# Reordering the query and key copies, the first maxima and the beta units of an attention stage

## The diff under test

The copies of the first queries move ahead of the last two pair loads and of the copy of the key rows; the second queries go between the two key halves of group 0, and group 1's first key half comes ahead of the load of the output weights. Group 0's first eight maxima move among the value products, ahead of tiles 6 and 7, with banks of their own; the other eight follow the value products. The four beta units of group 0 move into step 0. Of each later group, three of four beta units move from its first step to the step before, and ScalarE's copy of one waits only for the weights that have read the part of `betaT` it writes.

```diff
--- before.py
+++ after.py
@@ -181,10 +181,10 @@
 
     MAX_STEPS = (3, 2, 3, 3, 3, 2)
     KEY_STEPS = (1, len(MAX_STEPS))
+    BETA_EARLY = BETA_UNITS - 1
     MEAN_STEPS = [(g + 1) * TT + (TT - 2 if g + 2 < GROUPS else 2) for g in range(GROUPS - 1)]
     for g in range(GROUPS - 1):
-        if g:
-            step_units[g * TT] += beta_units(g)
+        step_units[g * TT] += beta_units(g)[BETA_EARLY if g else 0:]
         if g + 2 < GROUPS:
             for half in range(HALVES):
                 step_units[g * TT + KEY_STEPS[half]].append(("K", g + 2, half))
@@ -193,7 +193,8 @@
             step_units[g * TT + s] = units[:1] + step_units[g * TT + s] + units[1:n]
             units = units[n:]
         step_units[g * TT + len(MAX_STEPS)] += [("maxT", g + 1, q) for q in range(QT)]
-    step_units[(GROUPS - 1) * TT] += beta_units(GROUPS - 1)
+        step_units[g * TT + TT - 1] += beta_units(g + 1)[0:BETA_EARLY]
+    step_units[(GROUPS - 1) * TT] += beta_units(GROUPS - 1)[BETA_EARLY:]
 
     STEP_SPLITS = {step: (j, range(c, c + 1)) for j, some in ((O_ITEM, (2 * TT - 1, 2 * TT, 2 * TT + 3, 2 * TT + 4)),
                                                               (GU_BASE[1], (2 * TT + 6, 2 * TT + 7, 3 * TT + 3, 3 * TT + 5)))
@@ -209,30 +210,29 @@
 
     first_max = max_units(0)
     key_order = tiles(0, 1) + [("Q", 0)] + tiles(2, 3) + [("Q", 1), ("K", 0, 0)] + value_units(0, 1, 2) + tiles(4, 5)
-    key_order += value_units(3, 4, 5) + tiles(6, 7) + [("K", 1, 0), ("K", 0, 1)] + first_max[0:4] + value_units(6) + first_max[4:8]
-    key_order += [("K", 1, 1)] + first_max[8:16] + value_units(7) + [("maxT", 0, q) for q in range(QT)] + beta_units(0)
+    key_order += value_units(3, 4) + first_max[0:4] + value_units(5) + first_max[4:8] + tiles(6, 7) + [("K", 1, 0), ("K", 0, 1)]
+    key_order += value_units(6, 7) + first_max[8:16] + [("K", 1, 1)] + [("maxT", 0, q) for q in range(QT)]
 
 
     ACT_BETWEEN = [[], [("Q", 0)], value_units(1), value_units(4)]
     ACT_PARTS = [tiles(0, 1), tiles(2, 3) + [("Q", 1), ("V split",), ("K", 0, 0)] + value_units(0),
                  value_units(2) + tiles(4, 5) + value_units(3),
-                 value_units(5) + tiles(6, 7) + [("K", 1, 0), ("K", 0, 1)] + value_units(6) + [("K", 1, 1), ("betas", 0)]
-                 + value_units(7) + beta_units(0)]
+                 value_units(5) + tiles(6, 7) + [("K", 1, 0), ("K", 0, 1)] + value_units(6, 7) + [("K", 1, 1), ("betas", 0)]]
 
 
     DVE_PARTS = [
         [("own", 0), ("own", 1), ("var", 0), ("rstd", 0), ("pair", 2), ("pair", 3)] + tiles(0, 1),
         [("own", 2), ("own", 3), ("var", 1), ("Q", 0), ("rstd", 1), ("K split",), ("own", 4), ("own", 5)] + tiles(2, 3),
         [("pair", 4), ("V split",), ("K", 0, 0), ("pair", 5), ("var", 2), ("Q", 1), ("rstd", 2), ("pair", 6), ("pair", 7)] + tiles(4, 5),
-        [("own", 6), ("own", 7), ("var", 3), ("rstd", 3)] + tiles(6, 7)]
-    DVE_LAST = [u for u in key_order[key_order.index(("K", 1, 0)):] if u[0] not in ("V", "beta")]
+        [("own", 6), ("own", 7), ("var", 3), ("rstd", 3)]]
+    DVE_LAST = [u for u in key_order[key_order.index(first_max[0]):] if u[0] != "V"]
     j = 0
     for u in key_order:
         if u[0] == "max":
-            queue(u, (3, 4, 0, 7), j)
+            queue(u, (3, 0, 7) if j < len(first_max) // HALVES else (3, 4, 0, 7), j)
             j += 1
         elif u[0] != "V":
-            queue(u, {"hT2": (0, 7), "maxT": (0, 7), "beta": (0, 7), "Q": (1, 2), "K": (1, 4) if u[1] == 0 else (1, 2)}[u[0]], u[-1])
+            queue(u, {"hT2": (0, 7) if u[1] < TT - PER else (2, 4), "maxT": (0, 7), "beta": (0, 7), "Q": (1, 2), "K": (1, 4) if u[1] == 0 else (1, 2)}[u[0]], u[-1])
     j = 0
     for s in range(STEPS):
         for u in step_units[s]:
@@ -647,7 +647,7 @@
                         sp.wait_ge(short_out[n], 16 * len(range(n, OWN, 2)))
                     sp.wait_ge(filled, 16 * 3)
                 tiles = y_rows.rearrange("(c t p) d -> t p c d", c=CHOSEN, p=P)
-                for t in range(TILES[m]):
+                for t in range(TILES[m] - (PER if m == 0 else 0)):
                     n = (0, TT)[m] + t
                     if n >= 2:
 
@@ -746,16 +746,21 @@
 
 
             rows_of = kst[STACK:MAXIMA, :, :, :].rearrange("r b h k -> r (b h) k").bitcast(F32)
+            stack_queries(0)
+            for t in range(TT - PER, TT):
+                sp.wait_ge(pairs_added, t - 1)
+                sp.dma_start(pair[:, t % 2, :, :], y_rows.rearrange("(c t p) d -> t p c d", c=CHOSEN, p=P)[t]).then_inc(pair_in[t % 2], 16)
             wait_gu_split(sp, K_ITEM)
             sp.wait_ge(key_rows_ready, 1)
             sp.dma_start(rows_of[:, 1:, :], rows_of[:, 0:1, :].to_broadcast([2 * TT, 2 * HG - 1, TOK])).then_inc(key_rows_in, 16)
-            stack_queries(0)
-
-            for half in range(HALVES):
-                stack_keys(0, half)
+
+            stack_keys(0, 0)
             stack_queries(1)
+            stack_keys(0, 1)
+            stack_keys(1, 0)
             load_gu(O_ITEM)
-            for g in range(1, GROUPS - 1):
+            stack_keys(1, 1)
+            for g in range(2, GROUPS - 1):
                 for half in range(HALVES):
                     stack_keys(g, half)
             for half in range(HALVES):
@@ -1158,7 +1163,7 @@
                     act.wait_ge(unit_full, NUMBER[u])
                     if g:
 
-                        act.wait_ge(weight_ready, g * TT)
+                        act.wait_ge(weight_ready, (g - 1) * TT + (n + 1) * BANK // QUERIES)
                     nc.scalar.activation(betaT[:, n * BANK // QUERIES:(n + 1) * BANK // QUERIES, :],
                                          unit_bank(u).rearrange("p (j q) -> p j q", q=QUERIES), ACT.Copy).then_inc(beta_copied, 1)
 
@@ -2240,7 +2245,7 @@
                 if u == ("hT2", 2):
                     for t in OWN_ORDER[6:]:
                         own_rows(t)
-                if u == ("K", 0, 1) or u[0] == "V" and u[1] < 2:
+                if u in (("K", 0, 1), first_max[0]) or u[0] == "V" and u[1] < 2:
                     pe.wait_ge(x_added, OWN_IN[VALUE_BANK + u[1] if u[0] == "V" else BANK_OF[u]])
                 if u[0] == "V":
                     values(u[1])
```

## The computation

```python
# attention: 16 heads of 32, keys in blocks of 128
def step(carry, kv):
    out, l, m = carry
    k_j, v_j = kv
    s = jnp.einsum('bhnqd,bhkd->bhnqk', qb, k_j) * scale
    m_ij = jnp.max(s, axis=-1, keepdims=True)
    p = jnp.exp(s - m_ij)
    l_ij = jnp.sum(p, axis=-1, keepdims=True)
    m_new = jnp.maximum(m, m_ij)
    alpha = jnp.exp(m - m_new)
    beta = jnp.exp(m_ij - m_new)
    l_new = alpha * l + beta * l_ij
    pv = jnp.einsum('bhnqk,bhkd->bhnqd', p, v_j)
    out_new = alpha * l / l_new * out + beta * l_ij / l_new * pv
    return ((out_new, l_new, m_new), None)

x = x + 0.5 * _L0_ffn_ref(_layernorm(x), gate_up_proj, down_proj, router_w)   # 8 experts, top 2
x = x + _L0_attn_ref(_layernorm(x), w_qkv, w_out, b_out)
x = x + 0.5 * _L0_ffn_ref(_layernorm(x), gate_up_proj, down_proj, router_w)
```

## Baseline

| what | value |
|---|---|
| time, median of 3 | 473.91 us (470.53 to 474.78) |
| the profiled execution's own time | 473.04 us |
| its span, slowest core | 471.2 us (the eight: 464.4 to 471.2) |
| busy share | PE 88%, PEld 69%, DVE 71%, ACT 48%, POOL 26% |
| chain that ended last | PE 48%, DVE 25%, SPq 9%, issue 7%, DMA 5%, ACT 4% |
| TensorE busy, 236.0 to 256.2 us | 16.20 of 20.20 us, clock 1.00 |
| TensorE busy, 256.2 to 262.3 us | 0.71 of 6.10 us, clock 0.86 |
| TensorE busy, 262.3 to 290.0 us | 27.02 of 27.70 us, clock 0.91 |

### Its profile

One profiled execution on the slowest core, in us unless ns is written; L12 is line 12 of the kernel. 1 busy time (PEld: TensorE's weight loads), 2 busy tenths in 40 slices (PEclk: granted clock), 3 DMA queues, 4 the chain that ended last, 5 costly groups with the idle time before them and its releaser, 6 DMA issues.

```text
span 471.2 us, 8087 instructions; the slowest of 8 cores (464.4 to 471.2 us)
## 1 busy us (share of the span) xinstructions
PE 412.5 (88%) x2955; PEld 327.0 (69%) x2955; DVE 333.8 (71%) x744; ACT 225.1 (48%) x366; POOL 121.6 (26%) x130
## 2 busy tenths in 40 slices
PE   3788999999998899999976798998798976989885
PEld 3487998898897696778754555655454766878862
DVE  3885856665572758898274295797978764899977
ACT  1815364565553545254324145355466234785850
POOL 0014225334345010000010043232435302363400
PEclk9988999999999989999999799999979988998999
DMA  7975265775676244717436332125520616689532
GB/s 201 340 210 161 92 181 169 251 235 161 193 245 198 105 143 133 225 45 123 95 96 175 87 68 58 40 52 158 197 83 14 220 59 183 142 251 307 151 114 99
DMA packets 23157, 71.39 MB, mean 151 GB/s; under 512 B 4887, under 2 KB 7447, under 8 KB 20546
## 3 DMA queue, kind: packets, MB, share of 16 engines
q1 hardware_dynamic: 18898, 59.11, 43.1%
q0 software_dynamic: 4208, 11.63, 8.4%
HBM read 53.91 MB, written 9.44 MB: 134 GB/s over the span
## 4 chain that ended last, share of the span: by engine, by line
PE 48%; DVE 25%; SPq 9%; issue 7%; DMA 5%; ACT 4%; another core or an unknown queue 1%; POOL 0%; DVEq 0%; ACTq 0%; POOLq 0%
PE ps L1832 22%; PE ps L1997 7%; DVE gu_lo L1231 5%; PE ps L2202 4%; SPq L589 4%; SPq L743 4%; PE ps L2174 3%; PE ps L1928 3%; PE ps L2214 2%; PE ps L1849 2%; DVE block_max L1681 2%; DMA rows<-h_rows,token_row 2%; DMA x_sb<-x 1%; DMA pair<-y_rows 1%; PE ps L2279 1%
## 5 line engine op out<-in xcount | busy, mean ns | idle before, releaser
L1231 DVE TENSOR_TENSOR gu_lo<-gu_raw,gu_hi 128x704 fp32r<-128x704 f32 (+1 forms) x63 | 56.2, 918 | 23.9 <-ACT gu_hi L920 15.9
L791 POOL DMA_INDIRECT rows<-h_rows,token_row x31 | 34.9, 1127 | 102.4 <-DVE result_row L1371 94.0
L1681 DVE TENSOR_REDUCE block_max<-ps 128x4 f32<-128x512 f32 x64 | 42.0, 686 | 20.4 <-PE ps L2174 19.9
L920 ACT ACTIVATE gu_hi<-gu_raw 128x704 fp32r<-128x704 f32 (+1 forms) x68 | 49.7, 756 | 11.8 <-PE ps L2279 9.3
L1193 ACT ACTIVATE pair<-ps 128x1024 f32<-128x1024 f32 x32 | 32.7, 1022 | 30.9 <-PE ps L2214 30.8
L901 POOL TENSOR_TENSOR x_sb<-x_sb,block_weight 128x256 f32<-128x256 f32 x27 | 20.3, 750 | 89.0 <-DVE block_weight L1724 88.5
L1832 PE MATMUL ps<-rowsT_hi,gu_hi 128*128 128x288 f32 (+1 forms) x192 | 35.2, 305 | 3.4 <-issue 2.9
L2174 PE MATMUL ps<-kst,qst 96*128 96x512 f32 x64 | 28.8, 475 | 9.5 <-DMA kst<-kT_hi 5.7
L801 POOL DMA_INDIRECT y_rows<-y_sb,result_row x20 | 21.8, 1089 | 57.2 <-ACT y_sb L1014 48.8
L1849 PE MATMUL ps<-const 128*128 128x128 f32 x194 | 29.9, 318 | 7.4 <-DVE counts L1641 7.4
L1997 PE MATMUL ps<-dn_hi,actsT 128*128 128x512 f32 (+3 forms) x102 | 35.8, 408 | 0.0
(11 more groups left out here) (210 smaller groups left out, 913.0 us busy)
## 6 DMA issues: line engine op xcount, KB each, us to landing
gu_raw<-w_gu SPq DMA_DIRECT2D x14, 1408.0 KB
dn_raw<-w_dn SPq DMA_DIRECT2D x16, 768.0 KB, 7.5
pair<-y_rows SPq DMA_DIRECT2D x10, 512.0 KB, 5.2
kst<-kT_hi SPq DMA_DIRECT2D x62, 64.0 KB, 2.0
gu_raw<-w_attn SPq DMA_DIRECT2D x3, 1024.0 KB
x_sb<-w_gu SPq DMA_DIRECT2D x2, 1408.0 KB, 9.1
x_sb<-x SPq DMA_DIRECT2D x4, 512.0 KB, 7.7
kst<-kT_lo SPq DMA_DIRECT2D x31, 64.0 KB, 2.0
```

What stands on the lines that cost most here:

```text
L791: nc.gpsimd.indirect_dma_start(out=rows[0:rows_of_block, slot, :], out_offset=None, in_=h_rows, in_offset=bass.IndirectOffsetOnAxis(ap=tok ...
L920: nc.scalar.activation(gu_hi[:, j % 2, cols], gu_raw[place][:, cols], ACT.Copy).then_inc(gu_hi_done, 1)
L1231: v.tensor_tensor(gu_lo[:, j % 2, cols], gu_raw[raw_place(j)[0]][:, cols], gu_hi[:, j % 2, cols].bitcast(F32), ALU.subtract).then_inc(gu_l ...
L1681: v.tensor_reduce(block_max[:, q, half * HALF_BLOCKS:(half + 1) * HALF_BLOCKS, h], bank.rearrange("p (j k) -> p j k", k=P), AX.X, ALU.max) ...
```

## Expected

The prediction took SyncE's DMA queue as the limit: 5.8 us won ahead of the second scores plus 3 us at group starts, 8.8 us, less about half a microsecond given back, for 465.6 us, range 461.0 to 470.5.

## Measured

Run time went down by 1.5%.

The changed kernel takes 464.97 us (median of 4, 463.74 to 468.76) against 473.59 us of the kernel before timed with it (470.53 to 474.78): a ratio of 0.9846, 95% interval 0.9811 to 0.9882, or 7.3 us less by the ratio. The forecast was 465.6 us. The total came out near the forecast, but most of the gain lies where only a third of it had been put.

What follows compares the result with a forecast made beforehand.

Steps and rivals of the forecast that it cites:

- SyncE's queue was the limit around the first scores: Ahead of attention's first scores: no compute engine is the limit but SyncE's DMA queue, issuing one copy about every 0.63 us.
- The front of attention wins 5.8 us at the second scores: Start of attention, group 0: the second scores move from 263.3 to about 257.5, 5.8 us won.
- when the second half of group 0's keys is ready: Ahead of the first scores: second key half ready about 239, since maxima and two tiles run ahead; the queue waits.
- Group 0's four beta units cost 2.5 us inside step 0 and free the time before the first scores: Group 0's first step: four beta units cost TensorE about 2.5 us there, and none stand before the first scores.
- the first scores, forecast 4 us sooner: Start of attention: TensorE comes to its first scores at about 252, against 256.17 in the kernel before.
- The three later group starts win 1 us each: Starts of groups 1 to 3: three beta units one step sooner win 1 us a boundary, 3 us in all.
- two waits: Later group starts: ScalarE's beta copies wait 6.6 us for the last weights, TensorE's next maximum 6.4 us for the copies.
- Nearly all reaches the end: After attention: the next layer's loads move with it, so nearly all of 8.8 us arrives, about half a microsecond given back.

## Looking back

### Why the total was right and its parts were not

The main cause of the faster time is the beta change at the starts of head groups 1 to 3: three of the four units that turn the rescaling factors run one step sooner, and ScalarE's copy of each waits only for the weights that have read its own part. Alone on the kernel before it took the time to 468.92 us, a ratio of 0.9909, 4.3 of the 7.3 us. With it taken out of the changed kernel, what was left gave 1.3 us (ratio 0.9973). The two together make 5.6 us; the rest is within the intervals.

Step by step, with times in us after TensorE's first matmul on a core's own rows, medians of the eight cores, unless a core is named:

1. *SyncE's queue was the limit around the first scores.* Right. With only the order of its copies changed, TensorE's wait between the first and second scores (5.39 us on the slowest core, 2.9 to 5.4 over the cores) vanished, the second scores came at 73.6 us instead of 77.5, and the kernel took 0.9921 of the time before.

2. *The front of attention wins 5.8 us at the second scores.* Wrong, and this is the term that failed: the changed kernel has its second scores at 78.5 us, 1.0 later than before. The mis-sized step is when the second half of group 0's keys is ready. It had been put 2 us later than before. Its low part was split from 51.8 us on before, and from 57.8 us on after the change, 6.0 us later, because eight maxima now run ahead of it in TensorE's program order (two tiles, which the forecast named too, had run ahead of it before). The eight maxima cost more than their matmuls: they waited 1.32 us for the keys on the slowest core, then went at VectorE's pace, and a value product among them ran at half clock. So the queue that had been emptied early stood idle for 9.4 us there, waiting for those keys, and every copy behind them came late. With TensorE's order put back (the maxima behind both key halves again, their banks and the other engines' orders with them) and all else kept, the keys' split began at 52.0, the second scores came at 74.4 us and attention ended 4.2 us sooner. The path had moved from the queue to TensorE's program order, and a better queue couldn't help there. This accounts for 4.1 of the 6.8 us between the forecast and the measured second scores. The other 2.7 us the forecast had too high in any case: even with the maxima back the first scores came 1.5 us sooner than before, not 4.

3. *Group 0's four beta units cost 2.5 us inside step 0 and free the time before the first scores.* The cost was right at full clock: from the first scores to the second it took 1.3 us with the copies' order alone, where these units stand ahead of the first scores, and 4.0 us at a granted clock of 1.00 with the maxima back, where they stand between. In the changed kernel the same stretch took 5.7 us at a clock of 0.71. The win is not shown: put back ahead of the first scores they moved the second scores from 78.5 to 79.3 us, but in the two kernels with the maxima at their old place the second scores came sooner with the units ahead (73.6 us) than with them in step 0 (74.4). And the first scores, forecast 4 us sooner, came at 72.7 instead of 71.9 us, for the reason of step 2.

4. *The three later group starts win 1 us each.* Right in kind, too small: from the eighth scores to the end of attention went from 80.2 to 75.6 us, 4.6 us. The forecast had two waits for this, 6.6 us of ScalarE's copies for the last weights and 6.4 us of the maxima for the copies. The second it misread: 5.57 us of it were the wait for keys in group 0, and 0.9 us belong to the group starts. The wait for the last weights wasn't the only one. With the finer wait alone, all units left in their place, the three group starts (from a group's last scores to the third of the next) got 3.1 us shorter in sum; spreading the units over two steps gave another 2.0, since four units on two banks in one step wait for each other's copies and for VectorE's maxima. The steps after and before gave 0.4 back. Of the 4.6 us, 2.0 are a shorter busy time of TensorE for the same 644 matmuls, at a granted clock of 0.98 instead of 0.96, and the rest is idle time.

5. *What was left out: the clock after the wait.* Before, the second to the eighth scores took 22.1 us at a granted clock of 0.91; after the change the same work took 20.4 us at 0.99 (the slowest core of each), and with only the order of the copies changed it took 20.4 us at 1.00. In the kernel before, core 0, right behind the wait and two steps later:

```profile
264.68 1.08 PE L2202 MATMUL ps<-pair,v_sb 128*32 128x256 f32 x8
...
270.86 0.64 PE L2202 MATMUL ps<-pair,v_sb 128*32 128x256 f32 x8
```

The wait of 5.39 us was followed by matmuls at half speed, so its removal is worth 1.7 us more than the wait itself. That saved the front part: by the mean of the cores it was 0.6 us behind at the second scores (78.3 against 77.7) and 1.4 us ahead at the eighth (98.6 against 100.0). By the Trainium skill, "TensorE: Matmul & The Clock Gate", section "What's actually happening", the throttled state is the default and activity releases it; the trace agrees, with 0.81 in the stretch that holds the wait and 0.91 in the next.

6. *Nearly all reaches the end.* It did: attention ended 6.8 us sooner in the median core, and the kernel is 7.3 us faster. What came after attention was 1.3 us shorter, less than it differs between cores (102.5 to 105.2 us), and no run here explains it.

So the forecast of 465.6 us came close by luck. It was 4.5 us too high in its gain at the front (5.8 forecast, 1.3 left with the beta change taken out) and 1.6 us too low at the group starts (3 forecast, 4.6 measured). These don't cancel; the 1.3 us behind attention, which the forecast had not named, brought the total nearer, to 7.3 us by the ratio against the 8.3 forecast.

### What to carry to other kernels

When a queue is the limit and its order is to be improved, follow the item it waits for next back to the engine that makes it: work moved ahead of that item in the same engine's program takes back what the queue wins. Work that several buffers pass in turn (four units on two banks) costs more in one step than its busy time; spread it, and let each part wait only for what it overwrites. Price a long wait of TensorE with the slow matmuls behind it, not only with its own length. Before a summed wait is priced, look where its single waits stand: here one of 5.57 us in another stage made up most of 6.4 us. The two parts that won alone, the order of the copies (3.7 us) and the beta change of groups 1 to 3 (4.3 us), were not run together without the other two.

### What the runs showed of the hardware that was not expected

TensorE's clock fell after some short waits too. In the changed kernel's core 7 the granted clock was 1.00 from 182.88 to 226.00 us, and 0.77 from 226.0 to 233.5 us, after a wait of 1.32 us at 226.01; four matmuls of 128x512 took 1.91 instead of 1.09 us. In the kernel with the maxima back, the matmuls at 247.04 us on core 7 took 1.91 us as well, after a wait of 1.17 us and maxima that ran at VectorE's pace. But a wait of 1.18 us at 235.08 us on the same core was followed by four such matmuls in 1.10 us, so the length of one wait does not tell whether the clock falls.

In the kernel before, SyncE issues a copy of 64 KB every 0.63 us (0.59 us of an issue and 0.04 between): by that the 24 copies of queries and the 21 of group 0's keys take an estimated 28 us of its time. The Trainium skill, "DMA: Bandwidth & Descriptors", section "Rules for kernel authors", says that spreading DMAs over the issuing engines gives no bandwidth and saves only sequencer issue time. Here issue time is what bound; no run spread the copies further, so that stays open.
